# Placing the weight preparation inside the first pass over z

### Which function is being tuned?

```
x: (1,512,384,64)   z: (1,384,384,128)   H = 8 heads of 32
m  = groupnorm(x, 32 groups)
zn = layer_norm(z) * gamma_z + beta_z
w  = softmax_k(zn @ w_z + b_z + 1e9*(mask-1))           # per head, (384,384)
mn = layer_norm(m) * gamma_m + beta_m
v  = mn @ w_v + b_v;   g = sigmoid(mn @ w_g + b_g)
o[s,q] = sum_k w[q,k] v[s,k]                            # per head
out = x + (o * g) @ w_o + b_o
```

### What does the change do?

VectorE's preparation is cut into four pieces that stand inside the first pass: `prepare` after the second z block, `fold_z` after the third, `measure_weights` after the x chunk and `split_weights` after the sixth z block. TensorE's folds go into two pieces, in the turning steps b = 1 and b = 4; in b = 4 the piece stands behind the turning of the fifth z block, which waits for that block's load. GpSimd's all-reduce goes between its fourth and fifth z block. The issuing queue no longer waits for the parameters ahead of the third load. TensorE waits for the split weights only ahead of the main stage.

```diff
             for n in range(ITER):
-                if n == 2:
-                    sp.wait_ge(par_load, 12 * 16)
                 if n == BEFORE_X:
                     load_chunk(0)
                 load_z(n * ZB, n)
...
-            pool.wait_ge(wmax_ready, 1)
-            pool.partition_all_reduce(wmaxa[:, :], wmax[:, :], P, ABSMAX).then_inc(wmaxa_ready, 1)
+            pool.wait_ge(consts, 16)
...
                     for b in range(ITER):
+                        if first and not t and b == BEFORE_X:
+                            pool.wait_ge(wmax_ready, 1)
+                            pool.partition_all_reduce(wmaxa[:, :], wmax[:, :], P, ABSMAX).then_inc(wmaxa_ready, 1)
...
+            def prepare():
+                dve.wait_ge(par_load, 12 * 16)
...
+                   .then_inc(prep_w, 1)
+            def fold_z():
+                dve.wait_ge(wzprod, 1)
...
+                dve.tensor_copy(bzo[:, :], bank[7][:, H:2 * H + C]).then_inc(wz_ready, 1)
+            def measure_weights():
+                dve.wait_ge(wprod, 1)
...
+            def split_weights():
+                dve.wait_ge(wmaxa_ready, 1)
...
                         z_stats(b)
+                        if first and not t:
+                            if b == 1:
+                                prepare()
+                            if b == 2:
+                                fold_z()
...
                     ins.then_inc(xst_done, 1)
                     if last:
                         group_norm()
+                    if first and not t:
+                        measure_weights()
                     for b in range(BEFORE_X, ITER):
                         if last and b == ITER - 1:
                             mask_term(T - 1)
                         z_stats(b)
+                    if first and not t:
+                        split_weights()
...
             pe.wait_ge(consts, 16)
-            pe.wait_ge(prep_w, 1)
...
-            pe.wait_ge(w_ready, 1)
...
+            def fold_z():
+                pe.wait_ge(prep_w, 1)
...
+                    .then_inc(wzprod, 1)
+            def fold_vg():
+                mm(bank[6][:, :], drop_m[:, :], wvg_g[:, :], start=True, stop=False)
+                mm(bank[6][:, :], beta_sel[:, :], wvg[:, :], start=False, stop=False)
+                mm(bank[6][:, :], bias_sel[:, :], bvg[:, :], start=False, stop=True).then_inc(wprod, 1)
...
                             ins.then_inc(bk_pe, 1)
+                        if first and not t:
+                            if b == 1:
+                                fold_z()
+                                pe.wait_ge(wz_ready, 1)
+                            if b == 4:
+                                fold_vg()
...
             pe.wait_ge(xs_const, 4)
+            pe.wait_ge(w_ready, 1)
```

More of the change, by code:

```diff
@@ L194, in pair_weighted @@
         wprod = sem("wprod")
+        wzprod = sem("wzprod")
+        wz_ready = sem("wz_ready")
         wmax_ready = sem("wmax_ready")
@@ L699, in link @@
                 dve.wait_ge(dlink, links[0])
[L702 to L740, removed]
+            def prepare():
+                dve.wait_ge(par_load, 12 * 16)
+                dve.wait_ge(consts, 16)
+                dve.tensor_tensor(centre_m[:, :], ident[:, :], mean_m[:, :], op=ALU.subtract)
+                dve.tensor_copy(ident_h[:, :], ident[:, :])
+                dve.tensor_copy(beta_sel[:, C - 1:C], vec[0:C, 3:4])
+                dve.tensor_copy(beta_sel[:, 2 * C - 1:2 * C], vec[0:C, 3:4])
+                dve.tensor_scalar(wvg_g[:, :], wvg[:, :], vec[0:C, 2:3], None, ALU.mult)
+                dve.tensor_scalar(wz_g[:, :], wz[:, :], vec[:, 0:1], None, ALU.mult)
+                dve.tensor_scalar(beta_zb[:, :], mean_m[:, :], float(P), vec[:, 1:2], ALU.mult, ALU.mult)\
+                   .then_inc(prep_w, 1)
@@ new lines, in fold_z @@
+            def fold_z():
+                dve.wait_ge(wzprod, 1)
+                dve.tensor_scalar(wzc[:, 0:H], bank[7][:, 0:H], float(CZ) ** 0.5, None, ALU.mult)
+                dve.tensor_copy(bzo[:, :], bank[7][:, H:2 * H + C]).then_inc(wz_ready, 1)
+            def measure_weights():
+                dve.wait_ge(wprod, 1)
+                link(dve.tensor_copy(wfull[:, :], bank[6][:, :]))
+                for i in range(2):
+                    dve.tensor_reduce(wmax[:, i:i + 1], wfull[:, i * D:(i + 1) * D], axis=AX_X, op=ALU.max,
+                                      apply_absolute_value=True)
+                dve.tensor_reduce(wmax[:, 2:3], wo[:, :, :].rearrange("p a n -> p (a n)"), axis=AX_X, op=ALU.max,
+                                  apply_absolute_value=True).then_inc(wmax_ready, 1)
@@ new lines, in split_weights @@
+            def split_weights():
+                dve.wait_ge(wmaxa_ready, 1)
+                link(dve.tensor_scalar(wmaxa[:, :], wmaxa[:, :], 1e-30, None, ALU.max))
+                link(dve.tensor_scalar(wpow[:, :].bitcast(I32), wmaxa[:, :].bitcast(I32), 0x7F800000, None,
+                                       ALU.bitwise_and))
+                link(dve.reciprocal(wscale[:, :], wpow[:, :]))
+                dve.tensor_scalar(wback[:, :], wpow[:, :], 1.0 / W_TARGET, None, ALU.mult)
+                link(dve.tensor_scalar(wscale[:, :], wscale[:, :], W_TARGET, None, ALU.mult))
+                dve.tensor_tensor(oscale[:, :], wback[:, 0:1], wback[:, 2:3], op=ALU.mult)
+                for i in range(2):
+                    dve.tensor_scalar(wvg_hi[:, i * D:(i + 1) * D], wfull[:, i * D:(i + 1) * D], wscale[:, i:i + 1],
+                                      None, ALU.mult)
+                link(dve.tensor_scalar(wo_hi[:, :, :], wo[:, :, :], wscale[:, 2:3], None, ALU.mult))
+                for i in range(2):
+                    dve.scalar_tensor_tensor(wvg_lo[:, i * D:(i + 1) * D], wfull[:, i * D:(i + 1) * D],
+                                             wscale[:, i:i + 1], wvg_hi[:, i * D:(i + 1) * D], ALU.mult, ALU.subtract)
+                dve.scalar_tensor_tensor(wo_lo[:, :, :], wo[:, :, :], wscale[:, 2:3], wo_hi[:, :, :],
+                                         ALU.mult, ALU.subtract).then_inc(w_ready, 1)
@@ L971, in _ @@
             pe.wait_ge(consts, 16)
-            pe.wait_ge(prep_w, 1)
[L974 to L982, removed]
-            pe.wait_ge(w_ready, 1)
+            def fold_z():
+                pe.wait_ge(prep_w, 1)
+                mm(bank[7][:, 0:H], centre_m[:, :], wz_g[:, :], start=True, stop=True)
+                mm(bank[7][:, H:2 * H], beta_zb[:, :], wz[:, :], start=True, stop=False)
+                mm(bank[7][:, H:2 * H], ones_row[:, :], brow[:, 0:H], start=False, stop=True)
+                mm(bank[7][:, 2 * H:2 * H + C], ones_row[:, :], brow[:, H:H + C], start=True, stop=True)\
+                    .then_inc(wzprod, 1)
[3 more added lines that the diff above has]
+                mm(bank[6][:, :], bias_sel[:, :], bvg[:, :], start=False, stop=True).then_inc(wprod, 1)
             def turn_weights(t, half):
```

### Where does the old version spend its time?

One profiled execution on the slowest core, in us unless ns is written; L12 is line 12 of the kernel. 1 busy time (PEld: TensorE's weight loads), 2 busy tenths in 40 slices (PEclk: granted clock), 3 DMA queues, 4 the chain that ended last, 5 costly groups with the idle time before them and its releaser, 6 DMA issues.

```text
span 2869.0 us, 137851 instructions
## 1 busy us (share of the span) xinstructions
PE 2738.8 (95%) x62010; PEld 1859.0 (65%) x62010; DVE 2172.9 (76%) x3085; ACT 1823.1 (64%) x2424; POOL 1732.6 (60%) x624
## 2 busy tenths in 40 slices
PE   6877849999999999999999999999999999999998
PEld 4555536666666666666666666666666666666666
DVE  7999977777777777777777777777777777777775
ACT  4666646666666666666666666666666666666664
POOL 4777767666555666665556666655566666555650
PEclk9998979999999999999999999999999999999999
DMA  8988900111111111111111111111111111111111
GB/s 356 411 330 328 367 23 25 47 47 47 47 47 47 32 40 47 47 47 47 47 47 33 39 47 47 47 47 47 47 33 39 47 47 47 47 47 47 31 30 36
DMA packets 146942, 235.36 MB, mean 82 GB/s; under 512 B 4342, under 2 KB 135544, under 8 KB 135688
## 3 DMA queue, kind: packets, MB, share of 16 engines
q1 hardware_dynamic: 145216, 226.51, 22.6%
q0 software_dynamic: 192, 0.59, 0.1%
q10 hardware_dynamic: 1032, 0.21, 0.0%
HBM read 176.96 MB, written 50.33 MB: 79 GB/s over the span
## 4 chain that ended last, share of the span: by engine, by line
PE 84%; DVE 8%; issue 5%; POOL 2%; ACT 0%; ACTq 0%; DVEq 0%; DMA 0%; POOLq 0%
PE pair L1053 52%; PE pair L1101 10%; PE pair L1085 9%; DVE reg_o L832 4%; PE pair L1116 4%; PE pair L1118 3%; PE pair L1117 3%; PE pair L1071 3%; DVE reg_a L849 1%; DVE reg_g L797 1%; POOL ln_rstd L505 0%; POOL reg_z L495 0%; POOL reg_z L449 0%; POOL reg_x L510 0%; POOL reg_g L324 0%
## 5 line engine op out<-in xcount | busy, mean ns | idle before, releaser
L1053 PE MATMUL pair<-wth,reg_v 128*32 128x384 f16 x24576 | 1590.9, 327 | 1.2 <-ACT reg_g L643 1.0
L1053 PE MATMUL pair<-reg_w,reg_v 128*32 128x384 f16 x12288 | 1036.1, 326 | 0.3 <-issue 0.2
L923 DVE TENSOR_TENSOR reg_g<-pair,reg_g 128x768 f16<-128x768 f32 x512 | 490.2, 957 | 592.9 <-ACT reg_g L664 592.3
L1053 PEld LDWEIGHTS pair<-wth,reg_v 128*32 128x32 f16 x24576 | 655.4, 97 | 331.6 <-ACT reg_g L643 1.8
L643 ACT ACTIVATE reg_g<-pair,wback 128x768 f32<-128x768 f32 x512 | 460.8, 900 | 514.6 <-PE pair L1101 514.5
L918 DVE SCALAR_TENSOR_TENSOR pair<-pair,reg_g 128x768 f32<-128x768 f32 x512 | 492.1, 961 | 58.3 <-PE pair L1053 53.5
L912 DVE TENSOR_TENSOR reg_v<-pair,reg_v 128x1024 f16<-128x1024 f32 (+1 forms) x512 | 466.3, 952 | 3.3 <-ACT reg_v L652 3.3
L664 ACT ACTIVATE reg_g<-pair 128x768 f16<-128x768 f32 x512 | 412.7, 806 | 39.5 <-DVE pair L918 22.8
L1053 PEld LDWEIGHTS pair<-reg_w,reg_v 128*32 128x32 f16 x12288 | 329.7, 97 | 146.9 <-issue 3.0
L669 ACT ACTIVATE reg_a<-pair 128x768 f16<-128x768 f16 x256 | 207.7, 811 | 321.4 <-PE pair L1071 321.4
L510 POOL TENSOR_TENSOR reg_x<-reg_z,reg_x 128x1512 f16<-128x1512 f32 x64 | 197.2, 3082 | 345.4 <-ACT reg_x L622 345.4
(11 more groups left out here) (138 smaller groups left out, 3835.6 us busy)
## 6 DMA issues: line engine op xcount, KB each, us to landing
reg_v<-in_x SPq DMA_DIRECT2D x12, 4096.0 KB, 13.4
out<-reg_o SPq DMA_DIRECT2D x64, 768.0 KB, 4.6
reg_x<-in_L_conv_z SPq DMA_DIRECT2D x36, 1024.0 KB, 11.8
reg_z<-in_L_conv_z SPq DMA_DIRECT2D x36, 1024.0 KB, 12.3
reg_x<-in_x SPq DMA_DIRECT2D x32, 768.0 KB, 6.6
reg_z<-in_x SPq DMA_DIRECT2D x32, 768.0 KB, 6.6
mk<-in_L_conv_mask POOLq DMA_DIRECT2D x3, 192.0 KB, 2.8
reg_w<-in_L_conv_w_v ACTq DMA_DIRECT2D x1, 64.0 KB
```

The lines of the kernel that those rows point to most:

```text
L923: dve.tensor_tensor(gt[:, c % 4, 1, :, :], ps_o[c % 2], gt[:, c % 4, 0, :, :], op=ALU.subtract).then_inc(glo_sb, 1)
L1053: last = mm(ps_o[c % 2][32 * j:32 * j + 32, a, :], v[:, b, T * s + k, h * HC:(h + 1) * HC], w[:, k, h, :], start=k == 0 and n == 0, stop=k ...
```

### How fast was the old version?

| | |
|---|---|
| profiled execution, time / span | 2870.89 / 2869.0 us |
| busy share PE, DVE, ACT, POOL | 95%, 76%, 64%, 60% |
| z stage, 30 to 340 us: DVE L849, L832 | 106.5 us; 178.1 us (89.8 + 88.3) |
| DVE preparation: first part | 10.56 to 11.82 us |
| fold results and maxima | 19.75 to 21.63 us |
| scales and split | 22.20 to 25.14 us |
| sixteen z turns on PE / moves back | 1.97 us / 0.60 us |

### What was predicted before the run?

VectorE was taken to set the pace in the first pass; chunk, fold wait, maxima, z blocks and split put the second pass at 45.6 us instead of 50.5. With the main stage unchanged: 2867.2 us, range 2863.5 to 2872.

### What happened to the run time?

About level: a run takes 0.44% more time than it did.

The changed kernel takes 2883.7 us (median of five, 2881.5 to 2885.3) against 2871.2 us for the kernel before in the same comparison: a ratio of 1.0044, 95% interval 1.0029 to 1.0059. It is slower by 12.5 us where a gain of 5 was forecast.

A forecast was written before the change was run, and what follows sets the result against it.

The forecast's parts named there:

- even if the parameters come some microseconds late: VectorE's first pass: four z blocks and two preparation pieces, about 12.5 us, fit ahead of the chunk despite slightly late parameters.
- 3.5 us of DMA time won: Load queue: closing the hole left by the wait for the parameters brings later loads forward by about 3.5 us.
- The way to the other side: First pass: mixing with parameters and early reloads delays fifth block to about 33 us; second pass begins at 51.5; 2873 us.
- That the second pass sets the time: Main stage keeps its length, so what counts is how much earlier VectorE's second pass begins: 45.6 instead of 50.5 us.
- The loads themselves: First pass: the chunk lands at about 24.2 us instead of 27.7, the fifth block at 27.1 instead of near 30.6.
- the forecast start: VectorE's first pass: the x chunk is measured from 24.2 to 33.7 us.
- The new wait for the fold: After the chunk, VectorE waits 1.7 us for TensorE's fold, done at 35.4 us; its wide products take 5.7 us.
- The expected gain of 5 us: Whole kernel: second pass begins at 45.6 us instead of 50.5, a gain of 5 us, with transfers keeping up.

### Why was the prediction wrong?

**The main cause.** The changed kernel takes 2883.7 us instead of 2871.2, because its twelve parameter transfers land at 33.5 us instead of 10.6. The change took out the load queue's wait for the parameters, so 6 MB of z blocks and the 4 MB chunk were queued beside them, and the DMA engines served the two queues packet for packet: from 8 to 12 us 200 packets of either queue, and from 16 to 20 us, beside the chunk's rows of 32 KB, only 54 of either. VectorE and TensorE, which work in order, then stood at the first instruction that needs the parameters. VectorE stood for 21.74 us, and TensorE, whose first fold stands in order ahead of its further turns, for 23.3 us. With the queue's wait put back and all of the weaving kept, the kernel took 2868.95 us (ratio 0.999 to the kernel before, 0.998 to 0.9999). With only that wait taken out of the kernel before it took 2891.4 us, 19.8 more. Without the weaving the parameters landed 3 us earlier, at 30.4: the weaving lets VectorE free two z buffers early, and their new loads took turns with the parameters as well. With the first chunk cut into four transfers of 8 KB rows, the same bytes, the parameters landed at 26.1 us and the kernel took 2877.0.

**The step that failed.** The prediction said that the first four z blocks and the first two pieces of the preparation fit ahead of the chunk "even if the parameters come some microseconds late". Measured, they came 22.9 us late. It took the end of the queue's wait as 3.5 us of DMA time won, and saw what the wait had cost but not what it protected. The trace of the kernel before had the sign: 834 of the 1032 parameter packets passed between 8 and 9 us, when the two z loads queued so far were all but through and the wait kept the load queue empty. The stretch that was read as a hole in the transfers (10 to 12 us, 49 GB/s) came right behind it and was only the end of the same wait. At the 200 packets per 4 us that each queue moves beside z loads, the 834 would take some 17 us (an estimate from these counts), and at 54 per 4 us beside the chunk far more.

**The way to the other side** took the fifth z block to be delayed to 33 us by the mixing with the parameters, and the time to end at 2873 us. That is the mixing the wrong way round: measured, the fifth block landed at 27.0 and the large loads kept their pace (418 GB/s from 8 to 28 us, against 415 from 12 to 33 us in the kernel before), and the small transfers lost 23 us.

**That the second pass sets the time** was right: what counted was when VectorE begins it. It begins 11.5 us later, the main stage 11.6 us later, and the median is 12.5 us more.

**The loads themselves** came as forecast. The fifth block was expected at 27.1 us and landed at 27.0. The chunk was expected at 24.2; it was issued at 2.86 and landed 21.6 us later, at 24.5. It waited in its buffer for VectorE until 40.27, 16.1 us after the forecast start, and that is nearly the whole distance between the forecast beginning of the second pass, 45.6, and the measured 62.0.

**The new wait for the fold** was forecast at 1.7 us and measured at 2.40; that the two are near is luck. The forecast had TensorE turn the fifth block as soon as it landed and then fold for 5.7 us. Measured, TensorE came to that block only at 46.83, with the work that had piled up behind the parameters, and began the fold at 49.16, when VectorE was nearly through with the chunk; the fold then took 3.04 us at granted clock 1.00. How long the fold takes goes with TensorE's clock, which the prediction left out. With the queue's wait restored it took 5.78 us at 0.50, behind 3.36 us in which TensorE idled for the fifth block, and VectorE waited 3.31 us. With the wait ahead of the chunk TensorE idled only 0.27 us for that block, and the fold took 3.03 us at 1.00. The Trainium skill, "TensorE: Matmul & The Clock Gate", section "HAM oscillation — how this bites in real kernels", tells of loops whose waits for DMA let the clock drop, so that the matmuls behind each wait start slow. The trace with the wait restored agrees in part: the turning behind the wait still began at 1.00 (32 to 33 us), the clock was 0.55 from 33 to 34 us, and the whole fold ran at 0.50.

**The expected gain of 5 us** needed early loads and early parameters at once, which turns of one packet each don't give. With the queue's wait moved to stand ahead of the x chunk, the second pass began 3.2 us earlier than before, and the time was 2.3 us lower (ratio 0.999, 0.998 to 1.0). What the weaving is worth with the parameters in time is thus some 2 to 3 us, and its exact size stays open: with the wait restored to its old place the profiled run's second pass began no earlier than before (50.65 against 50.51), yet the median was 2.7 us lower.

### What carries over to other kernels?

A wait ahead of a queue of large loads that looks like a hole in the transfers may be what lets small transfers through: count the packets of each queue in that stretch and just ahead of it before you remove it, and price the small ones by their number over the rate at which packets of the large loads pass (here 200 in 4 us with rows of 8 KB, 54 with rows of 32 KB). If small transfers gate an engine that runs in order, let them land before the transfers with the longest rows are queued, or cut those rows. When a preparation is woven into a loop, each engine's order makes every piece a gate for all work behind it, so ask of each piece what happens if its input is 20 us late.

### What did the runs show of the hardware?

- Two queues with work were served packet for packet (200 and 200, 54 and 54, 226 and 226 in stretches of 4 us), whatever the packets' length, so a parameter packet of a few bytes came through only as often as a packet of 8 or 32 KB.
- While the parameters took turns with them the large loads kept their rate: 443 GB/s from 16 to 20 us in the changed kernel.
- TensorE's granted clock fell while it idled for the parameters. The windows of the changed kernel (stretch, length, busy of TensorE, its weight loads, VectorE, ScalarE and GpSimd, granted clock, DMA share, GB/s):

```profile
12.00:16.00 4.00, 0.00 (x0) 0.00 (x0) 0.00 (x0) 0.42 (x1) 3.04 (x2) 1.00 1.07 444
16.00:20.00 4.00, 0.00 (x0) 0.00 (x0) 0.00 (x0) 0.00 (x0) 0.00 (x0) 0.62 1.04 443
20.00:24.00 4.00, 0.00 (x0) 0.00 (x0) 0.00 (x0) 0.00 (x0) 0.00 (x0) 0.50 0.92 389
```

- Where the trace has no clock record yet, the profile shows 1.00. In the kernel before the fold's wide products took 5.7 us in a stretch shown at 1.00, close to the 5.78 us measured at 0.50; but the first clock record of that trace begins at 29.3 us. TensorE's own pace changes there, from 7 matmuls in a microsecond of turning to 10 of the same kind:

```profile
28.20:29.20 1.00, 1.00 (x7) 1.00 (x6) 1.00 (x4) 0.74 (x2) 0.00 (x0) 1.00 1.05 424
29.20:30.20 1.00, 1.00 (x10) 1.00 (x9) 1.00 (x4) 0.87 (x3) 0.00 (x0) 1.00 0.99 410
```

  So the fold of the kernel before most likely ran at the lower level, and the 5.7 us were no measure of it at the upper one.
